# Two decoder layers with mixtures of experts: weights arrive transposed instead of being turned on the chip

## What was changed

Ten weights come to the kernel with their last two axes swapped, and `L1_ffn_b1` comes reshaped and turned. The stages that turned weights and the bias are gone. The input projection's weight is loaded by the first DMA of the stage that uses it, as is the output projection's. The shared expert's weights are loaded and split while the output projection runs, the split at its end. In the routed stage each weight is split in three pieces of 128x1024 that read the loaded weight in SBUF; only the two fills of rows are left on TensorE, after all four slices of gate and up. The load of the weights after the next now waits for the split of the same buffer instead of for the last fill. The order on GpSimd is kept.

```diff
-def transpose_weights(nc, k, jobs, tag, under_way=None):
...
             @block.sync
             def _(sp):
+                sp.dma_start(wt[:, :, :], wt_dram.rearrange("(c p) f -> p c f", p=P)).then_inc(wt_in, 16)
                 for to, rows, sem in loads:
...
                 turn(0, 0)
+                pe.wait_ge(wt_in, 16)
...
-                sp.dma_start(gate[:, :], gate_dram).then_inc(gate_in, 16)
+                sp.dma_start(wo[:, :, :], wo_dram.rearrange("(c p) f -> p c f", p=P)).then_inc(wo_in, 16)
+                sp.dma_start(gateT[:, :, :], gate_dram.rearrange("(c p) e -> p c e", p=P)).then_inc(gate_in, 16)
+                for n, (w, _) in enumerate(shared):
+                    sp.dma_start(raws[n][:, :].rearrange("p (n c) -> p n c", c=w.shape[1]),
+                                 w.rearrange("(n p) c -> p n c", p=P)).then_inc(raw_in, 16)
...
                 for g in range(G - 3, G):
                     work(g, g % 2, g // 2)
+                for n, (_, split) in enumerate(shared):
+                    dve.wait_ge(raw_lead, n + 1)
+                    nc.vector.tensor_tensor(split[:, 1, :, :].rearrange("p a c -> p (a c)"), raws[n][:, :],
+                                            split[:, 0, :, :].rearrange("p a c -> p (a c)"), ALU.subtract).then_inc(raw_rest, 1)
...
                 rolled(act, work)
+                act.wait_ge(raw_in, 16 * len(shared))
+                for n, (_, split) in enumerate(shared):
+                    nc.scalar.copy(split[:, 0, :, :].rearrange("p a c -> p (a c)"), raws[n][:, :]).then_inc(raw_lead, 1)
                 evacuate_logits(G - 1)
...
-        FILLS = 8
+        FILLS, PIECES = CH, 3
...
-                        sp.wait_ge(psT_ok, FILLS * e + FILLS)
+                        sp.wait_ge(w_rest, PIECES * e + PIECES)
                         for dst, src in zip(raw[u], routed_weights(e + 2, drams)):
...
+                def weights(e, i, n, u):
+                    if n == 0:
+                        act.wait_ge(w_in[u], 48 * i + 48)
+                    nc.scalar.copy(flat(split[u][n][:, 0, :, :]), flat(raw[u][n])).then_inc(w_lead, 1)
...
-                        if not last:
-                            fill(e + 1, 2 * f, 1 - u)
+                        if not last and f < PIECES:
+                            weights(e + 1, i + u, f, 1 - u)
                         lead(e, f)
-                        if not last:
-                            fill(e + 1, 2 * f + 1, 1 - u)
+                    for n in range(0 if last else FILLS):
+                        fill(e + 1, n, 1 - u)
...
+                def weights(e, n, u):
+                    dve.wait_ge(w_lead, PIECES * e + n + 1)
+                    nc.vector.tensor_tensor(flat(split[u][n][:, 1, :, :]), flat(raw[u][n]), flat(split[u][n][:, 0, :, :]),
+                                            ALU.subtract).then_inc(w_rest, 1)
...
                     pe.wait_ge(rest_ok, 2 + FILLS * e + FILLS)
+                    pe.wait_ge(w_rest, PIECES * e + 2)
                     for f in range(FT):
                         pe.wait_ge(hid_ok, FT * e + f + 1)
                         pe_gate_up(nc, f, wg[u], wu[u], tokT[u], psG[f % 2][:, :], psU[f % 2][:, :]).then_inc(psGU_ok, 1)
-                        if not last:
-                            if f == 0:
-                                pe.wait_ge(w_in[1 - u], 48 * (i + u) + 48)
-                            if f == FT - 1:
-                                pe.wait_ge(rows_in, 16 * J0 * e + 32 * J0)
-                            fill(e + 1, 2 * f, 1 - u)
-                            fill(e + 1, 2 * f + 1, 1 - u)
+                    if not last:
+                        pe.wait_ge(rows_in, 16 * J0 * e + 32 * J0)
+                        for n in range(FILLS):
+                            fill(e + 1, n, 1 - u)
...
+                    pe.wait_ge(w_rest, PIECES * e + PIECES)
                     for pair in range(2):
                         pe_down(nc, pair, hid, wd[u], psY, lambda: pe.wait_ge(hid_rest, FT * e + FT)).then_inc(psY_ok, 1)
...
-def expert_bias(nc, k, raw, b1T):
...
-            transpose_weights(nc, k, [(t["L1_attn_w"], wt)], "wlin", ([wlin], [None]))
-            expert_bias(nc, k, b1, b1T)
...
+        if name in TURNED:
+            a = a.swapaxes(-1, -2)
+        if name == "L1_ffn_b1":
+            a = a.reshape(E1 * FT1, P).T
```

## What the kernel has to compute

```python
# layer 0
x = x + attention(layernorm(x), in_proj[768,256], out_proj[256,256])     # causal, 16 heads
h = layernorm(x)
logits = einsum('bsd,ed->bse', h, gate_w)                                # 16 experts
scores = softmax(logits).transpose(0, 2, 1)
topk_w, topk_idx = top_k(scores, 512)                                    # each expert takes 512 tokens
x_tok = take_along_axis(h[:, None], topk_idx[..., None], axis=2)
g = einsum('becd,efd->becf', x_tok, Wg)                                  # Wg, Wu: 16 x 512 x 256
u = einsum('becd,efd->becf', x_tok, Wu)
eo = einsum('becf,edf->becd', gelu(g) * u, Wd) * topk_w[..., None]       # Wd: 16 x 256 x 512
out = zeros.at[topk_idx].add(eo)
shared = einsum('bsf,df->bsd', gelu(h @ Ws_g.T) * (h @ Ws_u.T), Ws_d)
x = x + out + shared
# layer 1
q, k, v = split(layernorm(x) @ w.T)                                      # w: 768 x 256
x = x + linear_attention(q, k, v) @ w_out
x = x + top_2_of_8_experts(layernorm(x), gate_w, gate_b, w1, b1, w2, b2)
```

## Where the time went without the edit

| what | value |
|---|---|
| time, median of 3 runs | 2982.79 us (2982.38 to 2982.84) |
| span of the profiled execution, which is its own time | 2989.1 us |
| mean granted clock of TensorE | 0.929 |
| PE busy | 2555.5 us (85%) |
| PE weight loads busy | 1384.5 us (46%) |
| ACT busy | 1610.6 us (54%) |
| DVE busy | 1282.8 us (43%) |
| POOL busy | 638.8 us (21%) |

### Profiler output for the unedited kernel

The page is one execution under the profiler, slowest core; times in us unless marked ns, Lnnn a source line. Parts: engine busy times, 40 slices in busy tenths (PEclk is TensorE's granted clock), DMA queues, the critical chain, the costliest instruction groups (busy, mean ns, idle before and its releaser), DMA issues. The chain is left out here.

```text
span 2989.1 us, 43591 instructions
## 1 busy us (share of the span) xinstructions
PE 2555.5 (85%) x15528; PEld 1384.5 (46%) x15528; DVE 1282.8 (43%) x2634; ACT 1610.6 (54%) x1815; POOL 638.8 (21%) x551
## 2 busy tenths in 40 slices
PE   7769898989999898999778858888857989857998
PEld 4412222222222222222467657777744555536998
DVE  6712222222212121222446744444436777754664
ACT  2258787878888787888442213343322322213554
POOL 2200000000000000000003343444433343433543
PEclk9879999999999999999879978999978999977999
DMA  3231111110101111110020103444430000031542
GB/s 130 84 64 22 22 22 22 22 22 10 23 12 22 22 22 22 22 22 1 26 67 22 39 33 104 105 110 107 99 81 4 26 14 28 14 108 42 134 99 49
DMA packets 111730, 141.97 MB, mean 47 GB/s; under 512 B 18193, under 2 KB 98657, under 8 KB 108513
## 3 DMA queue, kind: packets, MB, share of 16 engines
q1 hardware_dynamic: 91616, 111.92, 15.0%
q0 software_dynamic: 19968, 27.96, 5.7%
HBM read 94.60 MB, written 44.99 MB: 47 GB/s over the span
## 5 line engine op out<-in xcount | busy, mean ns | idle before, releaser
L624 ACT ACTIVATE att_ring<-att_scores,att_bound 128x1536 f32<-128x1536 f32 x608 | 905.5, 1518 | 109.6 <-PE att_scores L689 105.6
L689 PE MATMUL att_scores<-att_qs,att_ks 96*128 96x512 bf16 (+3 forms) x2304 | 591.4, 370 | 76.7 <-issue 59.3
L689 PEld LDWEIGHTS att_scores<-att_qs,att_ks 96*128 96x128 bf16 x2304 | 176.5, 98 | 680.6 <-ACT att_ring L624 261.3
L711 PE MATMUL att_psO<-att_ring,att_vs 128*32 128x512 f32 x3584 | 483.4, 612 | 0.0
L648 DVE COPY att_osb<-att_psO 128x512 f32<-128x512 f32 x128 | 88.6, 692 | 544.5 <-PE att_psO L711 544.5
L764 POOL COPY att_vs<-values_vall 128x544 f32 (+1 forms) x16 | 10.7, 668 | 1129.0 <-PE att_psO L711 1128.1
L624 ACT ACTIVATE att_diag<-att_scores,att_bound 128x1280 f32<-128x1280 f32 x128 | 167.7, 1323 | 90.4 <-PE att_scores L689 89.3
L655 DVE TENSOR_REDUCE att_sums<-att_psO 128x68 f32<-128x272 f32 x128 | 56.2, 439 | 327.6 <-PE att_psO L718 327.0
L711 PEld LDWEIGHTS att_psO<-att_ring,att_vs 128*32 128x32 f32 x3584 | 70.8, 108 | 169.2 <-issue 107.2
L711 PE MATMUL att_psO<-att_diag,att_vs 128*32 128x128 f32 (+3 forms) x1024 | 145.7, 450 | 0.2 <-DVE att_diag L639 0.2
L639 DVE TENSOR_TENSOR att_diag<-att_diag,const_tri 128x256 f32<-128x256 f32 x256 | 97.3, 421 | 105.7 <-ACT att_diag L624 103.8
(11 more groups left out here) (385 smaller groups left out, 3810.9 us busy)
## 6 DMA issues: line engine op xcount, KB each, us to landing
experts_w<-L_ffn_w SPq DMA_DIRECT2D x16, 1024.0 KB, 6.3
att_qs<-qparts_dram SPq DMA_DIRECT2D x96, 128.0 KB, 4.7
att_ks<-kparts_dram SPq DMA_DIRECT2D x96, 128.0 KB, 7.1
first_o<-L_ffn_Wg SPq DMA_DIRECT2D x16, 512.0 KB, 4.1
first_o<-L_ffn_Wu SPq DMA_DIRECT2D x16, 512.0 KB, 5.1
first_o<-L_ffn_Wd SPq DMA_DIRECT2D x16, 512.0 KB, 5.9
qparts_dram<-qkv_part SPq DMA_DIRECT2D x24, 256.0 KB, 2.7
kparts_dram<-qkv_part SPq DMA_DIRECT2D x24, 256.0 KB, 3.0
```

Source lines behind the costliest of these rows:

```text
L624: nc.scalar.activation(dst, flat(scores[u % 2])[:, 0:dst.shape[1]], ACT.Exp, bias=bound[:, 0:1]).then_inc(p_ok, 1)
L689: ins = t.matmul(flat(scores[u % 2])[:, at:at + GW - q0], ks[j % NSTK][0:SROWS, kt * P:(kt + 1) * P], qs[j % NSTK][0:SROWS, qb * GW + q0:( ...
L711: ins = t.matmul(psO[n % 2][32 * c:32 * c + 32, GW - p.shape[1]:], vs[j % 2][:, GT * kg + c, :], p, start=m in STARTS and (qb > 0 or c == ...
```

## On the chip

Change in run time: +0.59%.

The changed kernel took 3002.66 us (median of four runs, 2997.07 to 3006.91), the kernel before 2982.82 us beside it: ratio 1.0059, 95% interval 1.0042 to 1.0076. It is slower by about 20 us, and the forecast was 2967 us. The profiled execution has a span of 3005.2 us against 2989.1 us, at a mean granted clock of 0.912 against 0.929.

The account below looks back on a forecast made before the run. It took the routed experts' loop through GpSimd, not TensorE, to set the pace. From 2982.8 it took 27.5 (stage boundaries and expert 0) and added 13 (clock): 2968 us; it predicted 2967, range 2952 to 2981.

Parts of the forecast that it names:

- The loop, not TensorE, sets the pace of the routed stage; weight transposes are not in it: Routed experts: scatter and gather issue, row transposes, down projection and scaling set the pace, some 24 to 25 us.
- Perhaps a little more for weight loads that now run beside the gathers: Routed experts: possible extra cost on top of the +13 us clock charge, given no figure in the sum.
- the worst case: Routed experts: every wait drops the clock (+2.6) and loads delay each gather 1 us; +36 in all, 2991 us.
- The clock, 13 us: Routed experts: longer TensorE waits slow the row transposes and down projection, +0.9 us x 14 = 13 us.
- the 1.0 of the forecast: Routed experts before the change: average excess from the fallen clock, about 1.0 us a cycle.
- its 1.5 to 2.5: Routed experts after the change: excess per cycle from the fallen clock with a wait twice as long, in us.
- GpSimd's issue, counted as unchanged (about 15 us): Routed experts' loop: issue of scatters and gathers takes about 15 us; no change to it was charged.
- Expert 0 gives 3.1 us back: Routed stage: only expert 0, whose successor's rows arrive in time, turns its removed fills into gain, 3.1 us.
- The gain between stages, 24.5 us: Serial stage boundaries: start -4, output projection -6, shared weights -9.5, linear attention -5; together -24.5 us.

## Review

### Why the prediction was wrong

The forecast had the kernel at 2967 us, some 16 us faster than before; it became 20 us slower. The main cause of the measured 20 us is a DMA collision that the change brought about in the routed experts. The load of the weights after the next used to wait for the last transposes of gathered rows, which come after the gathers. After the change it waits for the split of the same buffer and is issued in the middle of the four gathers. The rows then land in a median 5.0 us instead of 2.8, and TensorE, VectorE and ScalarE wait for them in a closed loop that runs through GpSimd. With the loads put back behind the row transposes, and all else changed, the kernel took 2974.7 us instead of 3002.7; of the 29.4 us between the two profiled spans, 24.8 lie in the routed stage, where rows now land earlier, and 4.8 in the attention stage, where nothing was edited. With the loads issued early in the kernel before, and nothing else changed, it took 3033.1 us instead of 2984.2. The Trainium skill, "DMA: Bandwidth & Descriptors", section "Issuing engines are not separate DMA queues", says that DMAs started by SyncE and by GpSimd run on the same 16 DMA engines and interleave. The traces agree: the gathers come from GpSimd and the loads from SyncE's queue, and the gathers landed 2.2 us later with the loads beside them.

That the kernel with the loads put back took 2974.7 us, inside the forecast's range of 2952 to 2981 us, is in part luck. Against the kernel before, its attention stage was 13.6 us shorter, which was not forecast. That nearly covered GpSimd's longer issue (10 us, not forecast) and a clock that cost 18 us instead of 13.

Point by point:

- **The loop, not TensorE, sets the pace of the routed stage; weight transposes are not in it.** Right. With 2.7 us of them taken out (the four slices of gate and up take 11.1 us together instead of 13.8) and the loads moved back, the wait grew from 3.4 to 6.8 us and the cycle did not get shorter (26.86 us against 24.90).
- **"Perhaps a little more for weight loads that now run beside the gathers".** This is the step that failed. The loads were seen, but they were given no figure in the sum, and only in the worst case 1 us a cycle. The later landing of the rows measured 1.74 us a cycle, 24 us over 14 cycles, and about 3 us more at expert 0. The load's issue could have been placed from the timeline of before: the old split of the third weight ended at about 1950 us, and gathers are issued from 1947 to 1952 there.
- **The clock, 13 us.** Right in kind and size. Transposes and down projection together take 6.84 us at full clock; they grew from 7.71 to 8.80 us a cycle, 1.09 x 14 = 15 us. So the excess before was 0.87 us, a little under the 1.0 of the forecast, and the excess after 1.96, within its 1.5 to 2.5. After waits of 6.5 us and more inside the loop all transposes ran at 1.97 us. The granted clock, looked at in one cycle, was 0.50 (1.2 GHz) after TensorE's 9.0 us of idling, and had risen to 1.00 (2.4 GHz) in the last 3 us of the down projection. The Trainium skill, "TensorE: Matmul & The Clock Gate", section "HAM oscillation — how this bites in real kernels", describes a kernel that starts each burst cold after waiting for DMAs, on every tile. The traces agree: after all 14 waits in the changed kernel's loop the transposes took 1.96 or 1.97 us, against 1.09 at full clock.
- **GpSimd's issue, counted as unchanged (about 15 us).** Missed. First scatter to first gather grew from 8.36 to 9.00 us and the gathers by 0.07, 10 us over 14 cycles. That it comes with the new routed stage is shown, since it is absent when the old one stands in the changed kernel (8.34). What in it lengthens the scatters is open. With VectorE's splits of the loaded weights replaced by a fill with zeros they stayed long (9.28), though ScalarE's reads of these weights stayed too. At expert 0 the same edit did act: with it the first two gathers were issued in 1.19 and 0.96 us, as before the change, and without it in 2.09 and 1.73. The Trainium skill, "SBUF — State Buffer", section "Who interferes with whom", says that a VectorE instruction with two SBUF inputs contends with a GpSimd instruction that reads SBUF. These gathers agree with it. By that rule alone the fill would also have freed the scatters, and there the measurement says no.
- **Expert 0 gives 3.1 us back.** Half right. From its row transposes to the next it gained 2.8 us, but its rows came later: from the first gather's issue to the transposes it took 11.5 us (1771.80 to 1783.26) instead of 6.9 (1801.37 to 1808.25), with the first two issues at 2.10 and 1.73 us beside the splits and the weight loads beside the other two.
- **The gain between stages, 24.5 us.** Right. Start 4.9, output projection about 6, shared weights 9.5, and linear attention 5.0 (from the last scatter to that stage's first load, 6.6 us instead of 11.5): 25.4 together. With these gains and the old routed stage the kernel took 2944.3 us, 40 us less than before; about 17 of the 40 lie in the attention stage and were not forecast.

In the changed kernel's trace: 28.9 us ahead at the routing constants (8.6 of them from the attention stage), 3.9 given back until the first row transposes, 2.8 gained by expert 0, 49.1 lost in 14 cycles, 3.7 gained behind them, 1.5 behind that: 16.1 us more span.

### What to carry to other kernels

When work is removed from an engine, look at what its last instruction released. A semaphore that counts transposes may also be what keeps a large load away from small latency-bound DMAs. Put large loads where the loop does not wait for small ones, and check the place in the timeline before counting a gain. If the removed work only lengthens a wait for data, it brings no time and may cost clock. And parts of a change deserve runs of their own: here the removed stages alone took the kernel down by 40 us (17 of them in a stage that nobody edited), and the new routed stage cost over 50.

### What the runs showed that was not expected

- The attention stage has the same code in all kernels, but from its first to its last score matmul it took 1267.5 and 1267.2 us in the two kernels that keep the old stages, and 1250.6 to 1258.7 in the six that do not. In the trace view of these matmuls the idle time put down to "issue" fell from 299.7 us before to 259.0 in the changed kernel. It is 9 to 17 us of gain that no edit explains; no run isolated it, and its cause stays open.
- A 128x1024 fill with zeros on VectorE (0.91 us) beside the indirect DMAs went with single scatter issues of up to 2.42 us, against 1.55 to 1.64 for 63 of the 64 in the kernel before.
- The length of the wait alone does not tell the clock. The eight profiles have 112 waits for rows inside the routed loop. After 69 of the 71 waits of 4.38 us and more the transposes took 1.96 or 1.97 us, half clock; after the other two (4.97 and 4.81 us) they took 1.74 and 1.78, with a granted clock of 0.69 and 0.66 in their first 0.8 us and 0.50 behind that. Of the 41 waits of 3.27 to 3.83 us, all 16 that came after a down projection of 6.97 us or longer were followed by half clock, and 21 of the 25 after one of 6.76 us or shorter by full clock. So a slow down projection goes with a slow start of the next; no run isolated this.
